# Graph layer stack on one core: the dense rows streamed from x in six stages from the first on, and a table of single slot values in place of a full copy of x

### What is the reference?

```python
edge_index = jnp.stack([src, dst])
h = jnp.maximum(_layernorm(x, axis=-1), 0.0)
x = x + _L0_gnn_ref(h, edge_index, ...)   # GAT: softmax over a target's edges, elu
h = jnp.maximum(_layernorm(x, axis=-1), 0.0)
x = x + _L1_gnn_ref(h, edge_index, edge_attr_64, ...)   # GAT with edge features
h = jnp.maximum(_layernorm(x, axis=-1), 0.0)
x = x + _L2_gnn_ref(h, edge_index, edge_type_8, ...)    # 8 relations, layernorm, gamma, beta
h = jnp.maximum(_layernorm(x, axis=-1), 0.0)
x = x + _L3_gnn_ref(h, edge_index, ...)   # GAT with self loops, layernorm, relu
```

### What was edited?

- The dense units read x itself, in 5 buffers, and add c0 there (one more 128x512 addition each; in a0 on DVE with the two other additions of a unit, from c0 on on POOL). They start in a0. The ticks that start them are spread as 30, 30, 38, 38, 42 and 20 over the chunks of a0, c0, a1, c1, a2 and r; the few left run at the end of r.
- In a0 and a1 DVE does the centring and scaling of the middle layernorm (as in a1 before), in c0, a2, c1 and r ACT does; POOL takes two further operations of a unit in c1 and r, as before.
- a0 no longer copies x. It stores the gathered source rows, plus c0, as rows 25088 and up of T2, which has now 2 x 25088 rows of 128. Gathered rows have 4 buffers instead of 2.
- c0 no longer scatters rows. A table SLOT of 100000 single values, all -1 at first, gets each target's slot by 196 indirect DMAs of 128 single values (26 in the masks stage, 54 in the softmax, 116 in c0), and 196 more in c0 look up each edge's source. From that DVE makes the row numbers for a1 and a2 (IDX2) and a3 (IDX3).

```diff
+SLOTS_IN_MASKS, SLOTS_BEFORE_C = 26, 80
...
+NX = 5
...
-    T2 = dram("T2", (EP + NDC * CH, F + 1))
+    T2 = dram("T2", (2 * EP, F))
     T3 = dram("T3", (EP + NDC * CH, F))
+    SLOT = dram("SLOT", (N, 1))
...
+    FLAG, IDX3 = GDST[:, :].bitcast(F32), SRC
...
+            sp.wait_ge(none, 1)
+            sp.dma_start(SLOT.rearrange("(p n) a -> p (n a)", n=800), HT[0:125, 0:800]).then_inc(st0, 16)
...
+            pool.memset(HT[0:125, 0:800], -1.0).then_inc(none, 1)
...
+    SPREAD = {"a0": 30, "c0": 30, "a1": 38, "c1": 38, "a2": 42, "r": 20}
+    FIRST, END = -1, NDC + LAG + 2
+    BEGIN, _t = {}, FIRST
+    for _ph in ("a0", "c0", "a1", "c1", "a2", "r"):
+        BEGIN[_ph] = _t
+        _t += SPREAD[_ph]
+
+    def ticks(ph, c):
+
+        if ph not in SPREAD:
+            return []
+        if c == NCH:
+            return list(range(BEGIN["r"] + SPREAD["r"], END))
+        n = SPREAD[ph]
+        return list(range(BEGIN[ph] + c * n // NCH, BEGIN[ph] + (c + 1) * n // NCH))
+
+    def stage_of(t):
+
+        return [ph for ph in BEGIN if BEGIN[ph] <= t][-1]
+
+    BY_ACT = {t: stage_of(t) not in ("a0", "a1") for t in range(FIRST, END)}
+    SHARED = {t: stage_of(t) in ("c1", "r") for t in range(FIRST, END)}
+    ADDS = {t: "dve" if stage_of(t) == "a0" else "pool" for t in range(FIRST, END)}
+
+    def at(t, lag):
+
+        d = t - lag
+        return 0 <= d < NDC, d, d % 4, d // 4
...
-        for lag in ((0, -1) if first else (-1,)):
-            ok, d, s, q = at(ph, j, lag, k)
...
-                sync_wait(sp, d_x3, d - 3)
-                sp.dma_start(X[s][:, :, :].rearrange("p g f -> p (g f)"),
-                             T2[bass.ds(d * CH + EP, CH), :].rearrange("(p g) f -> p (g f)", g=G)).then_inc(d_ld[s], 16)
...
+        for lag in ((-1, -2) if t == FIRST else (-2,)):
+            ok, d, s, q = at(t, lag)
             if ok:
...
+                at_least(sp, d_x3, d - NX + 1)
+                rows = min(CH, N - d * CH)
+                sp.dma_start(X[d % NX][0:rows // G, :, :].rearrange("p g f -> p (g f)"),
+                             x[d * CH:d * CH + rows, :].rearrange("(p g) f -> p (g f)", g=G)).then_inc(d_ld[d % NX], 16)
...
+    def dense_adds(eng, t):
+
+        okn, dn, sn, qn = at(t, -1)
+        ok1, d1, s1, q1 = at(t, 1)
+        ok5, d5, s5, q5 = at(t, 5)
+        if okn:
+            xn = X[dn % NX][:, :, :]
+            eng.wait_ge(d_ld[dn % NX], (dn // NX) * 16 + 16)
+            eng.tensor_tensor(xn, xn, wide(c0b[:, :]), ALU.add).then_inc(d_x1, 1)
         if ok1:
 
-            pool.wait_ge(d_u, d1 + 1)
-            x = X[s1][:, :, 0:F]
-            pool.tensor_tensor(x, x, be2b[:, :].unsqueeze(1).broadcast_to([P, G, F]), ALU.add).then_inc(d_xb, 1)
+            eng.wait_ge(d_u, d1 + 1)
+            x1 = X[d1 % NX][:, :, :]
+            eng.tensor_tensor(x1, x1, wide(be2b[:, :]), ALU.add).then_inc(d_xb, 1)
         if ok5:
 
-            pool.wait_ge(d_x3st[s5], q5 * 16 + 16)
-            pool.wait_ge(d_u3, d5 + 1)
+            eng.wait_ge(d_x3st[s5], q5 * 16 + 16)
+            eng.wait_ge(d_u3, d5 + 1)
             x3 = X3[s5][:, :, :]
-            pool.tensor_tensor(x3, x3, U3[s5 % 2][:, :, :], ALU.add).then_inc(d_xh, 1)
+            eng.tensor_tensor(x3, x3, U3[s5 % 2][:, :, :], ALU.add).then_inc(d_xh, 1)
+
...
-        index = {0: SRC, 1: SRC, 2: IDX2, 3: IDX2}[l]
...
+        index = {0: SRC, 1: IDX2, 2: IDX2, 3: IDX3}[l]
...
+                    for t in ticks(ph, c):
+                        dense_pool(pool, t)
...
-                    if l == 0:
-
-
-                        if first:
-                            for i in range(3):
-                                sp.dma_start(X[i][:, :, 0:F], x[i * CH:(i + 1) * CH, :].rearrange("(p g) f -> p g f", g=G)).then_inc(x_ld[i], 16)
-                        sync_wait(sp, x_st[3], c * 16)
-                        if last:
-                            row = (NDC - 1) * CH
-                            sp.dma_start(X[3][0:(N - row) // G, :, 0:F], x[row:N, :].rearrange("(p g) f -> p g f", g=G)).then_inc(x_ld[3], 16)
-                        else:
-                            sp.dma_start(X[3][:, :, 0:F], x[bass.ds((c * 4 + 3) * CH, CH), :].rearrange("(p g) f -> p g f", g=G)).then_inc(x_ld[3], 16)
-                        for i in range(4):
-
-                            sync_wait(sp, x_add, c * 4 + (i + 1))
-                            sp.dma_start(T2[bass.ds((c * 4 + i) * CH + EP, CH), :].rearrange("(p g) f -> p (g f)", g=G),
-                                         X[i][:, :, :].rearrange("p g f -> p (g f)")).then_inc(x_st[i], 16)
-                        sync_wait(sp, d_ldr[b], (q + 1) * 64)
-                        sp.dma_start(D0[bass.ds(c * CH, CH), :].rearrange("(g p) f -> p g f", p=P), DR[b][:, :, :]).then_inc(st_d0[b], 16)
-                        if not last:
-                            for i in range(3):
-                                sync_wait(sp, x_st[i], c * 16 + 16)
-                                sp.dma_start(X[i][:, :, 0:F], x[bass.ds((c * 4 + 4 + i) * CH, CH), :].rearrange("(p g) f -> p g f", g=G)).then_inc(x_ld[i], 16)
...
+                def store_first(c):
+
+                    sp.wait_ge(d_ldr[c % NB], times(c, 4))
+                    sp.dma_start(D0[c * CH:(c + 1) * CH, :].rearrange("(g p) f -> p g f", p=P), DR[c % NB]).then_inc(st_d0[c % NB], 16)
+                    sp.wait_ge(s_x1, c + 1)
+                    sp.dma_start(T2[EP + c * CH:EP + (c + 1) * CH, :].rearrange("(g p) f -> p g f", p=P), SR[c % NB]).then_inc(st_s0[c % NB], 16)
...
-                        for i in range(4):
-                            dve.wait_ge(x_ld[i], c * 16 + 16)
-                            dve.tensor_tensor(X[i][:, :, 0:F], X[i][:, :, 0:F],
-                                              c0b[:, :].unsqueeze(1).broadcast_to([P, G, F]), ALU.add).then_inc(x_add, 1)
...
+                    if l == 0:
+                        dve.wait_ge(s_st, c + 1)
+                        dve.wait_ge(s_tr, c + 1)
+                        dve.tensor_tensor(SR[b], SR[b], wide(c0b[:, :]), ALU.add).then_inc(s_x1, 1)
...
+    slots_stored, slots_found = lasting("slots_stored"), lasting("slots_found")
+
+    def slot_scatter(pool, i):
+
+        pool.indirect_dma_start(out=SLOT, out_offset=bass.IndirectOffsetOnAxis(ap=ENDO[:, i:i + 1], axis=0),
+                                in_=SLOTF[:, i:i + 1], in_offset=None, bounds_check=N - 1,
+                                oob_is_err=False).then_inc(slots_stored, 16)
+
+    def slot_gather(pool, i):
+
+        pool.indirect_dma_start(out=FLAG[:, i:i + 1], out_offset=None, in_=SLOT,
+                                in_offset=bass.IndirectOffsetOnAxis(ap=SRC[:, i:i + 1], axis=0)).then_inc(slots_found, 16)
...
+                for i in range(0, SLOTS_IN_MASKS):
+                    slot_scatter(pool, i)
...
+            if l == 0:
+                @block.gpsimd
+                def _(pool):
+                    for i in range(SLOTS_IN_MASKS, SLOTS_BEFORE_C):
+                        slot_scatter(pool, i)
...
+                    dve.tensor_copy(NMR[:, :], SRC[:, :]).then_inc(ix, 1)
+                    dve.tensor_scalar(MEAN[:, :], SLOTF[:, :], EP + 1.0, None, ALU.add).then_inc(ix, 1)
+                    dve.wait_ge(ix, 2)
+                    dve.tensor_scalar(NMR[:, :], NMR[:, :], EP + 1.0, None, ALU.add).then_inc(ix, 1)
+                    dve.wait_ge(slots_found, 16 * NT)
+                    dve.wait_ge(ix, 3)
+                    dve.scalar_tensor_tensor(MEAN[:, :], FLAG, 0.0, MEAN[:, :], ALU.is_lt, ALU.mult).then_inc(ix, 1)
+                    dve.scalar_tensor_tensor(NMR[:, :], FLAG, 0.0, NMR[:, :], ALU.is_lt, ALU.mult).then_inc(ix, 1)
+                    dve.wait_ge(ix, 5)
+                    dve.tensor_tensor(IDX2[:, :], MEAN[:, :], FLAG, ALU.add).then_inc(ix, 1)
+                    dve.tensor_tensor(IDX3[:, :], NMR[:, :], FLAG, ALU.add).then_inc(ix, 1)
+                    dve.wait_ge(ix, 7)
...
-                        for g in range(G):
-                            pool.indirect_dma_start(
-                                out=T2[:, :], out_offset=bass.IndirectOffsetOnAxis(ap=ENDN[:, c * G + g:c * G + g + 1], axis=0),
-                                in_=NEW[b][:, g, :], in_offset=None, bounds_check=EP + N - 1, oob_is_err=False).then_inc(sc[b], 16)
...
+                jobs = NT - SLOTS_BEFORE_C + NT
+
+                def body(k, j):
+                    c = k * 4 + j
+                    for t in ticks(ph, c):
+                        dense_pool(pool, t)
+                    if l == 0:
+                        for n in range(c * jobs // NCH, (c + 1) * jobs // NCH):
+                            i = n + SLOTS_BEFORE_C - NT
+                            if i < 0:
+                                slot_scatter(pool, NT + i)
+                            else:
+                                if i == 0:
+                                    pool.wait_ge(slots_stored, 16 * NT)
```

(146 more changed lines are left out.)

495 lines of the change are left out of this document (204 added, 291 removed).

### Where does the old version spend its time?

The page is one execution under the profiler, slowest core; times in us unless marked ns, Lnnn a source line. Parts: engine busy times, 40 slices in busy tenths (PEclk is TensorE's granted clock), DMA queues, the critical chain, the costliest instruction groups (busy, mean ns, idle before and its releaser), DMA issues. The chain is left out here.

```text
span 4074.3 us, 48161 instructions
## 1 busy us (share of the span) xinstructions
PE 2843.5 (70%) x8712; PEld 1346.9 (33%) x8712; DVE 3092.8 (76%) x11838; ACT 2272.0 (56%) x6945; POOL 2532.5 (62%) x2318
## 2 busy tenths in 40 slices
PE   1656561553798983666677776888888599469997
PEld 1222220211343431333344443444444333134443
DVE  3444435665699996999999998999999633479997
ACT  0222220211687871999888885777777655223333
POOL 1777760666555650666677774777777577247786
PEclk7888885555899996889777777999999799789998
DMA  2999982876444542777644453555555255379997
GB/s 77 270 270 278 276 258 97 193 186 162 130 136 131 146 133 76 211 214 214 200 143 145 148 149 107 164 162 159 156 163 164 89 161 160 104 242 324 330 322 228
DMA packets 742417, 741.12 MB, mean 182 GB/s; under 512 B 98065, under 2 KB 530610, under 8 KB 742116
## 3 DMA queue, kind: packets, MB, share of 16 engines
q1 hardware_dynamic: 698212, 650.88, 53.3%
q0 software_dynamic: 43904, 87.17, 8.9%
HBM read 486.78 MB, written 254.11 MB: 182 GB/s over the span
## 5 line engine op out<-in xcount | busy, mean ns | idle before, releaser
L712 PE MATMUL Q<-WW,U3T 128*128 128x256 f32 x1568 | 490.9, 467 | 0.0
L778 POOL DMA_INDIRECT ARENA<-T,IDX x392 | 391.2, 998 | 125.7 <-issue 106.0
L609 POOL TENSOR_TENSOR X<-X,be2b 128x512 f32<-128x512 f32 x196 | 235.2, 1200 | 297.9 <-ACT UU L679 211.1
L712 PEld LDWEIGHTS Q<-WW,U3T 128*128 128x128 f32 x1568 | 341.7, 229 | 152.4 <-issue 100.6
L892 DVE TENSOR_TENSOR X<-X,c0b 128x512 f32<-128x512 f32 x196 | 136.1, 695 | 304.3 <-DMA X<-in_x_dram 302.7
L646 ACT ACTIVATE U<-X,SMnm,SMr 128x128 f32<-128x128 f32 x784 | 321.1, 482 | 63.2 <-DVE SMnm L534 63.2
L1544 POOL DMA_INDIRECT T<-ARENA,ENDN x196 | 197.9, 1010 | 217.8 <-DVE ARENA L1486 163.6
L987 PE MATMUL BK<-ARENA,CC 128*128 128x512 f32 x392 | 243.2, 705 | 78.4 <-ACT ARENA L927 78.4
L906 DVE BATCH_NORM_STATS2 STS<-ARENA 128x6 f32<-128x128 f32 x784 | 169.3, 278 | 167.5 <-DMA ARENA<-T,IDX 167.5
L1717 PE MATMUL BK<-ARENA,W2T 128*128 128x512 f32 x392 | 223.9, 678 | 102.0 <-DVE ARENA L1835 102.0
L778 POOL DMA_INDIRECT ARENA<-in_x_dram,SRC x196 | 203.8, 1040 | 145.0 <-POOLq L98 77.4
(11 more groups left out here) (268 smaller groups left out, 7979.3 us busy)
## 6 DMA issues: line engine op xcount, KB each, us to landing
ARENA<-AL SPq DMA_DIRECT2D x296, 256.0 KB
T<-X SPq DMA_DIRECT2D x196, 258.0 KB, 3.7
ARENA<-T SPq DMA_DIRECT2D x196, 258.0 KB, 3.3
X<-T SPq DMA_DIRECT2D x196, 258.0 KB, 3.9
T<-X SPq DMA_DIRECT2D x196, 256.0 KB, 3.4
X<-in_x_dram SPq DMA_DIRECT2D x195, 256.0 KB, 5.9
out_dram<-O SPq DMA_DIRECT2D x195, 256.0 KB, 3.1
T<-ARENA SPq DMA_DIRECT2D x98, 258.0 KB
```

What stands on the lines that cost most here:

```text
L609: pool.tensor_tensor(x, x, be2b[:, :].unsqueeze(1).broadcast_to([P, G, F]), ALU.add).then_inc(d_xb, 1)
L712: last = te.matmul(Q[:, g, :], U3T[s5 % 2][:, g * P:(g + 1) * P], WW3[:, :], start=False, stop=g % 2 == 1)
L778: pool.indirect_dma_start(out=SR[b][:, g, :], out_offset=None, in_=source, in_offset=bass.IndirectOffsetOnAxis(ap=index[:, c * G + g:c * G ...
```

### How fast was the old version?

| what | value |
|---|---|
| time, median of 3 (lowest to highest) | 4085.0 us (4075.63 to 4087.62) |
| profiled execution: time, span | 4076.11 us, 4074.3 us |
| busy share: VectorE (DVE), PE, GpSimd (POOL), ScalarE (ACT) | 76%, 70%, 62%, 56% |
| DMA | 741.12 MB, mean 182 GB/s |

### Faster or slower?

The edit cost 2.8% of the run time.

| | before | changed |
|---|---|---|
| median (lowest to highest) | 4080.3 us (4070.6 to 4087.6) | 4194.3 us (4180.1 to 4203.4) |
| ratio, 95% interval | | 1.0278 [1.0238, 1.0318] |
| span of the profiled execution | 4074.3 us | 4198.1 us |
| DMA traffic | 741 MB | 639 MB |
| busy: VectorE, PE, GpSimd | 3093, 2844, 2533 us | 3287, 2883, 2847 us |

The same stretches in the changed kernel; the lines answer in order to those of the earlier trace rows (a0, c0, a1, c1, r), each taken from the stage's first to its last VectorE instruction on edges, c0 up to the start of a1.

A forecast was written before the change was run, and what follows sets the result against it. Each stage has its own limit: GpSimd in a0 and c0, VectorE in a1, c1 and r, three engines level in a2. Terms -10 -100 -60 -165 -40 +225 +5 = -145, so 3940 us, range 3830 to 4040.

The forecast's parts named there:

- Taking the copy away uncovers GpSimd in a0.: In a0: without the copy, 392 indirect DMAs of about 1.25 us fill GpSimd for 490 of 500 us; -10 us.
- The slot scatters ahead of c0 may cost 5 us.: Before c0: the 80 slot scatters there may lengthen the softmax; +5 us.
- c0 grows by 225 us, set by GpSimd's queue.: In c0: 312 small indirect DMAs (400 us), 30 units' additions (110 us) and some waits in GpSimd's queue; +225 us.
- a1, c1 and r get shorter by 8, 5.5 and 6 us for each unit taken out, a1 also by its flag steps: -100, -60, -165.: In a1, c1, r, full on VectorE: removing 11, 11 and 29 units, and a1's flag steps, gives -100, -60, -165 us.
- a2, -40.: In a2: 7 units of about 7 us leave, but GpSimd, ScalarE and VectorE are level there; -40 us.
- strongest case for slower: In a0 and c0: in-order engines stall on dense operands, both grow by 200 us more, ending at 4140 us; slower 0.08.

### Why was the prediction wrong?

It forecast 3940 us, faster, and the kernel took 4194 us, against 4080 us before. The step that failed: the added addition of c0 for each dense unit, on GpSimd, was priced in c0 alone and put at nothing in a1, c1, a2 and r. **The main cause is what the change gave GpSimd to do: 392 indirect DMAs for the slot table and one more addition for each dense unit.** With both left out the kernel took 0.966 of the time before; with both in, 1.028. Left out alone, the table gave 127 us of span and the addition 193 us, both 278 us (109, 176 and 252 us by the ratios to the kernel before beside which each ran). With the dense units back in the four later stages the kernel took 4406 us: leaving out the copy, with its 100 MB, had been worth 27 us in a0, and spreading the dense units over more stages 206 us.

The sum was -145 us and the span grew by 124. Of the 269 us between them 67 arose in r, 65 in a1, 44 ahead of c0, 35 in c1, 34 in a0, 26 in c0 and 10 in a2 (the stages behind r took back 11). Step by step, with the stage times of the traces:

1. *Taking the copy away uncovers GpSimd in a0.* Right. Without copy and dense units a0 took 486 us, and 513 before. In it GpSimd issued one indirect DMA after another, 0.95 us each and 0.30 us between. That is the 1.25 us with which 490 us were predicted, but by luck: the prediction added it up from 1.05 and 0.30, which make 1.35 us and 529. What was missed is that dense work on VectorE slows the making of descriptors: with 30 units in the stage an indirect DMA took 1.14 and 0.98 us for sources and targets instead of 0.96 and 0.94, and a0 537 us. Most of this lies in 27 of 382 indirect DMAs: those that ran beside the last two of a unit's additions on VectorE took 2.24 us on average, the others 0.97 us. The sum had -10, measured was +24.

2. *The slot scatters ahead of c0 may cost 5 us.* Wrong size: 49 us. 80 of them at 1.3 us or more are 104 us of queue in stages of which GpSimd had used nothing, but whose length was 101 us in all. Without the table the stretch was 97 us, with it 150. In the changed kernel VectorE's first instruction of c0 comes 43 us after the last of the softmax's (7 us without the table), waiting for loads that come behind the barrier, and the barrier for GpSimd. Its last scatter of the stage and the first loads of c0:

```profile
767.15 0.97 POOL L1093 DMA_INDIRECT SLOT<-SLOTF,ENDO  x1 [0.30 <-issue]
773.32 1.70 SPq L1384 DMA_DIRECT2D ARENA<-AL  x4
```

An engine that is idle in a stage has only the stage's length to offer, and barriers cut it to pieces.

3. *c0 grows by 225 us, set by GpSimd's queue.* Near: 251 us. A single value costs GpSimd the same 1.3 us as a whole row, as assumed (1.00 us busy and 0.33 idle, against 1.01 and 0.28). But the mechanism is only half of it. Without the table's DMAs c0 was still 511 us with 30 dense units, against 320 before: VectorE was busy 85%, and waited 67 us for ScalarE, which loads a function table twice for each tick, that is for each dense unit started (60 loads of 1.28 us, against 8 in the whole kernel before), because exp and square root alternate. ScalarE in turn waited 89 us for VectorE there. Two limits lie 60 us apart.

4. *a1, c1 and r get shorter by 8, 5.5 and 6 us for each unit taken out, a1 also by its flag steps: -100, -60, -165.* This step failed most: -35, -25, -98. The prices were near as marginal ones: between the two placements of the ticks a tick made a difference of 8.1, 5.1 and 6.5 us. But the units that stayed became dearer. With as many units as before, a1, c1, a2 and r were 62, 31, 31 and 96 us longer. The prediction took the added c0 addition into account in c0 alone, and took it as free where GpSimd was only half busy. Left out of the changed kernel, it gave 69 us in a1, 38 in c1, 13 in a2 and 21 in r. Without the addition a1, c1 and a2 were 104, 63 and 43 us shorter than before the change, where 100, 60 and 40 had been forecast: there the missed term is the whole miss. r was 119 us shorter, still not 165. In r VectorE had been full before; after the change, with 20 units over 49 chunks, it sat idle for ScalarE and TensorE (61 of 500 us, 2800:3300), so that time taken off it was no longer all time of the stage. Its waits there, with us in total, times and longest:

```profile
DVE ARENA L1825 <- ACT BK L1781: 38.6, 25, 1.5
DVE ARENA L1870 <- PE BK L1726: 22.1, 19, 2.5
```

5. *a2, -40.* Measured -30.

How an addition on a half idle engine lengthens a stage is seen in a1. VectorE's instruction L605 (the addition of two tiles in SBUF that ends the middle layernorm, 128x128, four for each unit) took 933 ns on average, against 347 ns once the additions were on VectorE. 61 of 152 took more than 1 us, and each of these ended 0.15 or 0.16 us after the end of a GpSimd addition; nine stood through three additions of 1.28 us in a row, up to 4.54 us. Moving all three additions of a1 to VectorE put about 70 us of work on the full engine (38 units, 0.61 us from one addition to the next) and made the stage 49 us shorter, 439 instead of 488 us. Moving only the c0 addition there made a1 as short as leaving it out (495 and 498 us). The Trainium skill has this in "SBUF — State Buffer", section "Who interferes with whom": a VectorE instruction with two SBUF inputs contends with a GpSimd instruction that reads SBUF. Its section "SBUF: two separate sides" adds that whichever starts first keeps the shared ports for the whole instruction and the other fully blocks. The trace agrees: VectorE stood to the end of the addition, not for a share of it, and 49 of the 61 began after the addition's start. The other 12 have a start up to 0.66 us before it, and the trace does not show why they stood.

The same standing still is most of the 96 us by which r was longer with its 50 units: two VectorE steps with two inputs, one of 128x4 and one of 128x128, took 51 and 49 us more than before and ended right behind GpSimd's operations. And it is why in c1 the addition costs 62 us on VectorE and 38 us on GpSimd: on VectorE it took 1723 ns there, against 684 ns in a1, and 37 of 38 ended 0.55 us after the end of a GpSimd addition.

What stays open: the two steps of r mostly end behind the two further operations of a unit that GpSimd takes in r, and these ran before the change too. So it is their place in time that changed, and by what was not isolated; nor was it why r lost 46 us less than forecast even without the addition, beyond VectorE's waits for ScalarE and TensorE. That the table loads of ScalarE belong to c0's second limit is read from the waits and was not tried by an experiment. TensorE's granted clock was 0.81 on average with the change and 0.83 before; what that costs was not isolated either, but in a1 and c1 VectorE was busy 479 of 488 and 366 of 370 us, which leaves it little.

The forecast's strongest case for slower (both early stages growing by 200 us more from stalls, 4140 us) did not happen either. The two were 34 and 26 us above the forecast; the rest came from the later stages and from the masks.

### What carries over to other kernels?

Before traffic is taken away, look at what else is full in the stage: 100 MB less were worth 27 us, as descriptor making by GpSimd stood right behind at 1.25 us or more per indirect DMA, whether it moves rows or single values. Count indirect DMAs, not bytes. An addition on GpSimd isn't free because GpSimd is half idle: where VectorE is full and the addition can meet an instruction of VectorE with two inputs in SBUF, price it at its whole duration on VectorE too. The same addition on VectorE (0.6 us instead of 1.3) was cheaper in a1 and c0, and dearer in c1, where it met another addition of GpSimd: look at what runs beside it.

### What did the runs show of the hardware?

- An instruction of VectorE with a single tile as input stood still as well. In c0 of the changed kernel the clipping step (L1515) took 1109 ns on average against 486 ns before the change, and the elu step (L1485), which has two inputs, 1326 ns against 688 ns. 16 of 49 clipping steps were long, up to 4.49 us, and each ended 0.28 to 0.30 us after the end of a GpSimd addition; beside indirect DMAs alone it took 0.54 us at most. First the changed kernel (VectorE, 777:1343), then the kernel before (705:1010):

```profile
L1485 DVE SCALAR_TENSOR_TENSOR ARENA<-ARENA 128x512 f32<-128x512 f32 x49 | 65.0, 1326 | 93.3 <-ACT ARENA L1463 79.5 <-ACT ARENA L1462 13.8
L1515 DVE TENSOR_SCALAR ARENA<-ARENA,b0c 128x512 f32<-128x512 f32 x49 | 54.4, 1109 | 1.7
```

```profile
L1495 DVE SCALAR_TENSOR_TENSOR ARENA<-ARENA 128x512 f32<-128x512 f32 x49 | 33.7, 688 | 16.9 <-ACT ARENA L1468 12.5 <-ACT ARENA L1469 2.8 <-issue 1.6
L1523 DVE TENSOR_SCALAR ARENA<-ARENA,b0c 128x512 f32<-128x512 f32 x49 | 23.8, 486 | 1.8
```

- The other way round, additions and scans on VectorE stretch the making of descriptors. In a0 of the changed kernel one indirect DMA in a row of 0.94 to 1.20 us took 2.29 us beside two additions of 0.69 us, and in the masks stage one scatter in a row of 0.97 us took 2.31 us beside scans of 784 columns.

```profile
301.16 1.07 POOL L805 DMA_INDIRECT ARENA<-in_x_dram,GDST  x1 [0.30 <-issue]
302.53 2.29 POOL L799 DMA_INDIRECT ARENA<-in_x_dram,SRC  x1 [0.30 <-issue]
...
302.71 0.69 DVE L624 TENSOR_TENSOR X<-X,be2b 128x512 f32<-128x512 f32 x1
303.32 0.69 DVE L630 TENSOR_TENSOR X<-X,U 128x512 f32<-128x512 f32 x1
```

```profile
637.64 0.97 POOL L1093 DMA_INDIRECT SLOT<-SLOTF,ENDO  x1 [0.30 <-issue]
638.92 2.31 POOL L1093 DMA_INDIRECT SLOT<-SLOTF,ENDO  x1 [0.30 <-issue]
...
638.66 1.79 DVE L1124 TENSOR_TENSOR_SCAN ARENA<-ARENA 128x784 f32<-128x784 f32 x1 [10.91 <-DMA ARENA<-CNR]
```

- Both kinds of standing still are counted as busy time: in r, with the dense units back in the four later stages, VectorE was busy 792 us instead of 693 us before the change, with about as many instructions (2722, from 2697), so a busy share near 100% does not say that an engine has that much work.
